# Reordering the steps of two attention stages and moving the mask preparation from VectorE to ScalarE

### What does this kernel compute?

```python
# block 2, "masked": with biases and a mask
qm = _split_heads(q @ Wq.T + bq)
km = _split_heads(k @ Wk.T + bk)
vm = _split_heads(v @ Wv.T + bv)
scores = jnp.einsum('bnlh,bnph->bnlp', qm, km) / np.sqrt(HEAD_DIM).astype(np.float32)
scores = jnp.where(mask, scores, MASK_FILL)
attn = jax.nn.softmax(scores, axis=-1)
out = jnp.einsum('bnlp,bnph->bnlh', attn, vm)
return out.transpose(0, 2, 1, 3).reshape(B, L, D_MODEL) @ Wo.T + bo
...
# block 5, "cross": the same without biases and mask
x = x + _L0_attn_ref(_layernorm(x, axis=-1), ...)
x = x + _L0_xattn_ref(_layernorm(x, axis=-1), ctx_1024, ctx_1024, mask_BxS2_bf1, ...)
x = x + _L0_ffn_ref(_layernorm(x, axis=-1), ...)
x = x + _L1_attn_ref(_layernorm(x, axis=-1), ...)
x = x + _L1_xattn_ref(_layernorm(x, axis=-1), ctx_1024, ...)
x = x + _L1_ffn_ref(_layernorm(x, axis=-1), ...)
```

### Which lines change?

The order of the operations in a step changes on three engines, two PSUM banks swap users, and the mask preparation moves.

- TensorE: queries and keys of t+1 come directly behind the values of t-1, then the turned maxima, the output projection, the values' projection, the turned rows, and last the turned scores and the subtraction.
- Banks: the values' projection shares bank 0 with the queries, the output projection goes to bank 2. The waits follow the banks.
- VectorE: the keys are kept directly behind the maxima and their split.
- ScalarE: makes `mask` and `fill` for t+2 (two activations, in place of two VectorE operations) behind the exponentials; the turned rows are kept last instead of before the queries. VectorE keeps the copy of one mask column.

```diff
@@ -1046,12 +1046,13 @@
             mcol = sb("mcol", [P, B], U8)
             fcol = sb("fcol", [P, B])
             fnow = sb("fnow", [P, G])
+            fparts = sb("fparts", [P, 2])
 
         score_bank = [bank(f"score{u}") for u in range(UH)]
         turn_bank = [bank(f"turn{u}") for u in range(UH)]
-        y_bank = q_bank = score_bank[0]
+        q_bank = v_bank = score_bank[0]
         k_bank = xT_bank = score_bank[1]
-        v_bank = score_bank[2]
+        y_bank = score_bank[2]
         max_bank = score_bank[3]
         out_bank = turn_bank[0]
 
@@ -1062,6 +1063,7 @@
         col_loaded = signal("mask_columns_loaded")
         col_ready = signal("mask_columns_ready")
         mask_ready = signal("mask_ready")
+        fnow_ready = signal("mask_column_picked")
         bv_ready = signal("bv_spread")
         bvo_filled = signal("bvo_filled")
         bvo_ready = signal("bvo_ready")
@@ -1185,9 +1187,10 @@
                 pe.wait_ge(v_kept, upto(r, t))
                 if real(r, t + 1):
                     pe.wait_ge(xT_kept, upto(r, t + 1))
+                wait_count(pe, y_kept.sem, y_kept.at(r, t - 2))
                 wait_done(pe, mT_kept, r, t - 1)
                 if masked:
-                    pe.wait_ge(mask_ready, upto(r, t, 3))
+                    pe.wait_ge(mask_ready, upto(r, t, 2))
                     for u in range(UH):
                         pe.matmul(score_bank[u][:, :], onesb[tile(u), :], bc(fill[tile(u), t % G, :, :], [2 * HD, UH, S]),
                                   start=True, stop=False, skip_group_check=True)
@@ -1238,7 +1241,7 @@
             def output(r, t):
                 pe.wait_ge(oT_ready, upto(r, t))
                 if real(r, t + 2):
-                    pe.wait_ge(mx_ready[0], upto(r, t + 2))
+                    pe.wait_ge(mx_ready[2], upto(r, t + 2))
                 pe.wait_ge(y_kept.sem, y_kept.at(r, t))
                 for k in range(CH):
                     mm = pe.matmul(y_bank[:, 0:D], oT[:, t % 2, k * S:(k + 1) * S], wo[:, k, :], start=(k == 0), stop=(k == CH - 1))
@@ -1267,11 +1270,10 @@
             def queries(r, t):
                 pe.wait_ge(xT_kept, upto(r, t))
                 wait_done(pe, mx_ready[0], r, t - 1)
-                wait_count(pe, y_kept.sem, y_kept.at(r, t - 2))
                 project(q_bank, wq, [xT[:, t % 2, k * S:(k + 1) * S] for k in range(CH)]).then_inc(q_filled, 1)
 
             def project_values(r, t):
-                wait_done(pe, mx_ready[2], r, t - 1)
+                pe.wait_ge(q_kept, upto(r, t))
                 for k in range(CH):
                     mm = pe.matmul(v_bank[:, 0:D], cT[:, t % G, k, :], wv[:, k, :], start=(k == 0), stop=(k == CH - 1))
                 mm.then_inc(v_filled, 1)
@@ -1288,21 +1290,19 @@
                     scores(r, t)
                 if real(r, t - 1):
                     values(r, t - 1)
+                if real(r, t + 1):
+                    queries(r, t + 1)
+                    keys(r, t + 1)
+                if real(r, t):
+                    turn_max(r, t)
                 if real(r, t - 2):
                     output(r, t - 2)
                 if real(r, t + 1):
-                    keys(r, t + 1)
+                    project_values(r, t + 1)
+                if real(r, t + 2):
+                    turn_rows(r, t + 2)
                 if real(r, t):
                     turned_scores(r, t)
-                if real(r, t + 2):
-                    turn_rows(r, t + 2)
-                if real(r, t + 1):
-                    queries(r, t + 1)
-                if real(r, t):
-                    turn_max(r, t)
-                if real(r, t + 1):
-                    project_values(r, t + 1)
-                if real(r, t):
                     subtract_max(r, t)
 
             all_steps(pe, step)
@@ -1316,7 +1316,7 @@
 
                 wait_done(act, o_filled, r, t - 2)
                 if masked:
-                    act.wait_ge(mask_ready, upto(r, t, 3))
+                    act.wait_ge(fnow_ready, upto(r, t))
                 for u in range(UH):
                     act.wait_ge(turned[u], upto(r, t))
                     act.activation(pT[:, t % 2, u, :], turn_bank[u][:, :], ACT.Exp,
@@ -1355,22 +1355,35 @@
                 act.copy(v[:, t % 2, :, :].rearrange("p n (a d) -> p n a d", a=3)[:, :, 0:3:2, :],
                          v_bank[:, 0:D].rearrange("p (n i d) -> p n i d", n=CH * UH, i=2)).then_inc(v_kept, 1)
 
+            def spread_mask(r, t):
+
+                i = t % G
+                act.wait_ge(mask_loaded[i], turns(r, t) * 16)
+                wait_done(act, k_kept, r, t - G)
+                wait_done(act, scored[UH - 1], r, t - G)
+                act.activation(mask[:, i, :], mrow[:, i, :], ACT.Copy, scale=HD ** -0.5).then_inc(mask_ready, 1)
+                act.activation(fill[:, i, 0, :], mrow[:, i, :], ACT.Identity, scale=fparts[:, 0:1], bias=fparts[:, 1:2]).then_inc(mask_ready, 1)
+
             if masked:
+                act.wait_ge(col_ready, 3)
                 for k in range(CH):
                     act.copy(bv_wide[:, k, :], bc(bv[:, k:k + 1], [P, P])).then_inc(bv_ready, 1)
 
             def step(r, t):
                 if real(r, t - 1):
                     exponentials(r, t - 1)
+                if masked and real(r, t + 2):
+                    spread_mask(r, t + 2)
+                if real(r, t - 1):
                     keep_output(r, t - 1)
-                if real(r, t + 2):
-                    keep_rows(r, t + 2)
                 if real(r, t + 1):
                     keep_queries(r, t + 1)
                 if real(r, t):
                     keep_max(r, t)
                 if real(r, t + 1):
                     keep_values(r, t + 1)
+                if real(r, t + 2):
+                    keep_rows(r, t + 2)
 
             all_steps(act, step)
 
@@ -1407,22 +1420,10 @@
                 dve.tensor_tensor(rows.slot[:, t % 2, :], st.x[:, seq(r, t)], y_bank[:, 0:D], ALU.add).then_inc(y_kept.sem, 1)
                 rows.take_stats(dve, r, t, y_kept.sem, y_kept.at(r, t + 1))
 
-            def spread_mask(r, t):
-
-                i = t % G
-                dve.wait_ge(mask_loaded[i], turns(r, t) * 16)
-                wait_done(dve, k_kept, r, t - G)
-                wait_done(dve, scored[UH - 1], r, t - G)
-                dve.tensor_scalar(mask[:, i, :], mrow[:, i, :], HD ** -0.5, None, ALU.mult).then_inc(mask_ready, 1)
-                dve.wait_ge(mask_ready, upto(r, t, 3, 1))
-                dve.tensor_scalar(fill[:, i, 0, :], mask[:, i, :], -HD ** -0.5, parts[:, 0:1], ALU.add, ALU.mult).then_inc(mask_ready, 1)
-                wait_done(dve, exp_ready[UH - 1], r, t - G)
-                dve.tensor_copy(fnow[:, i:i + 1], fcol[:, seq(r, t, 1)]).then_inc(mask_ready, 1)
-
             def keep_keys(r, t):
                 dve.wait_ge(k_filled, upto(r, t))
                 if masked:
-                    dve.wait_ge(mask_ready, upto(r, t, 3))
+                    dve.wait_ge(mask_ready, upto(r, t, 2))
                     for c in range(CH):
                         done = dve.scalar_tensor_tensor(kT[:, t % 2, c, :], k_bank[:, c * S:(c + 1) * S], bk[:, c:c + 1], mask[:, t % G, :],
                                                         ALU.add, ALU.mult)
@@ -1430,6 +1431,11 @@
                     done = dve.tensor_scalar(kT[:, t % 2, :, :].rearrange("p c k -> p (c k)"), k_bank[:, 0:D], HD ** -0.5, None, ALU.mult)
                 done.then_inc(k_kept, 1)
 
+            def pick_column(r, t):
+
+                wait_done(dve, exp_ready[UH - 1], r, t - G)
+                dve.tensor_copy(fnow[:, t % G:t % G + 1], fcol[:, seq(r, t, 1)]).then_inc(fnow_ready, 1)
+
             def recips(r, t):
 
                 dve.wait_ge(o_kept, upto(r, t))
@@ -1445,22 +1451,26 @@
             if masked:
                 dve.wait_ge(col_loaded, 16)
                 dve.tensor_scalar(fcol[:, :], mcol[:, :], -MASK_FILL, MASK_FILL, ALU.mult, ALU.add).then_inc(col_ready, 1)
+                dve.tensor_scalar(fparts[:, 0:1], parts[:, :], HD ** -0.5, None, ALU.mult).then_inc(col_ready, 1)
+                dve.tensor_scalar(fparts[:, 1:2], parts[:, :], -HD ** -0.5, None, ALU.mult).then_inc(col_ready, 1)
                 dve.wait_ge(bvo_filled, 1)
                 dve.tensor_tensor(bvo[:, :], turn_bank[1][:, 0:D], bo[:, :], ALU.add).then_inc(bvo_ready, 1)
+
+                dve.wait_ge(col_ready, 3)
 
             def step(r, t):
                 if real(r, t):
                     for u in range(UH):
                         row_max(r, t, u)
                     split_max(r, t)
+                if real(r, t + 1):
+                    keep_keys(r, t + 1)
                 if real(r, t + 3):
                     normalise(r, t + 3)
                 if masked and real(r, t + 2):
-                    spread_mask(r, t + 2)
+                    pick_column(r, t + 2)
                 if real(r, t - 2):
                     add_rows(r, t - 2)
```

(2 more changed lines are left out.)

### What does the profiler show before the change?

One profiled execution on the slowest core, in us unless ns is written; L12 is line 12 of the kernel. 1 busy time (PEld: TensorE's weight loads), 2 busy tenths in 40 slices (PEclk: granted clock), 3 DMA queues, 4 the chain that ended last, 5 costly groups with the idle time before them and its releaser, 6 DMA issues. The chain is left out here.

```text
span 3043.0 us, 58731 instructions
## 1 busy us (share of the span) xinstructions
PE 2416.0 (79%) x20358; PEld 1632.4 (54%) x20359; DVE 1536.5 (50%) x3597; ACT 1012.1 (33%) x2226; POOL 789.7 (26%) x1073
## 2 busy tenths in 40 slices
PE   4888988787884656988889878886999740699997
PEld 2555555555662333666666655555666540466665
DVE  3554444566666886555555544444666442122222
ACT  2444444444443443223332222222444300122222
POOL 2433334211111222222222221221111107222222
PEclk9898888999997878888787889998999855899999
DMA  3000000100000001000000000000000282222222
GB/s 95 1 0 0 0 0 1 59 15 13 12 9 18 0 0 37 1 0 0 0 0 0 0 17 0 0 0 17 15 12 13 75 274 92 49 45 45 46 46 35
DMA packets 74173, 79.19 MB, mean 26 GB/s; under 512 B 13424, under 2 KB 69104, under 8 KB 74096
## 3 DMA queue, kind: packets, MB, share of 16 engines
q1 hardware_dynamic: 54032, 54.47, 5.9%
q0 software_dynamic: 13296, 17.77, 3.5%
q10 hardware_dynamic: 6768, 5.92, 0.6%
HBM read 46.67 MB, written 31.46 MB: 26 GB/s over the span
## 5 line engine op out<-in xcount | busy, mean ns | idle before, releaser
L2692 POOL DMA_INDIRECT out<-tile_result,tile_home x71 | 110.5, 1557 | 325.6 <-DVE tile_result L2794 320.6
L1850 POOL TENSOR_TENSOR perf_f<-perf_f,perf_floor 128x512 f32<-128x512 f32 x128 | 133.1, 1040 | 226.4 <-ACT perf_f L2022 226.4
L1914 PE MATMUL perf_wide_bank<-weights_odd,perf_qk 128*128 128x512 f32 x256 | 163.4, 738 | 4.2 <-DVE perf_f L2083 3.6
L2769 DVE TENSOR_TENSOR tile_y<-tile_silu,tile_up_bank 128x512 f32<-128x512 f32 x71 | 48.8, 688 | 230.1 <-PE tile_up_bank L2717 230.1
L2022 ACT ACTIVATE perf_f<-perf_f 128x512 f32<-128x512 f32 x128 | 80.6, 630 | 236.4 <-DVE perf_f L2083 236.4
L835 ACT ACTIVATE self_sc<-self_wide_bank,self_mx 128x96 f32<-128x96 f32 x512 | 132.3, 360 | 78.3 <-DVE self_mx L941 78.2
L1385 DVE TENSOR_REDUCE mask_mx<-mask_score_bank 128x4 f32<-128x512 f32 x128 | 79.5, 683 | 113.4 <-PE mask_score_bank L1197 113.4
L2717 PE MATMUL tile_gate_bank<-moe_w,tile_xT 128*128 x284 | 135.5, 600 | 0.4 <-issue 0.4
L2079 DVE TENSOR_REDUCE perf_mx<-perf_wide_bank 128x8 f32<-128x512 f32 x128 | 87.9, 687 | 93.3 <-PE perf_wide_bank L1914 91.1
L2733 PE MATMUL tile_res_bank<-moe_w,tile_yT 128*128 x568 | 134.2, 379 | 0.0
L2717 PE MATMUL tile_up_bank<-moe_w,tile_xT 128*128 x284 | 133.9, 594 | 0.0
(11 more groups left out here) (376 smaller groups left out, 5825.7 us busy)
## 6 DMA issues: line engine op xcount, KB each, us to landing
slot_x<-moe_unused SPq DMA_DIRECT2D x1, 9159.0 KB, 43.5
tile_rows<-slot_x SPq DMA_DIRECT2D x71, 129.0 KB, 2.1
moe_w<-in_moe_w SPq DMA_DIRECT2D x8, 1024.0 KB, 13.9
stream<-in_x SPq DMA_DIRECT2D x4, 1024.0 KB, 13.9
mask_cT<-in_ctxT SPq DMA_DIRECT2D x32, 128.0 KB, 2.1
cross_cT<-in_ctxT SPq DMA_DIRECT2D x32, 128.0 KB, 2.1
out<-stream ACTq DMA_DIRECT2D x1, 4096.0 KB, 21.3
moe_w<-in_moe_w SPq DMA_DIRECT2D x8, 512.0 KB, 12.3
```

The costliest lines, as they stand in the source:

```text
L1850: pool.tensor_tensor(flat, flat, bc(floor[:, :], [P, HH * NF]), ALU.add).then_inc(f_ready.sem, 1)
L1914: pe.matmul(wide.bank(u)[:, :], qk[:, w, c, t * S:(t + 1) * S], omega[:, :], start=True, stop=True).then_inc(wide.filled(u), 1)
L2692: pool.indirect_dma_start(out, bass.IndirectOffsetOnAxis(home[:, t.slot:t.slot + 1], 0), res[:, t.slot, :], None, compute_op=ALU.add).then ...
```

### How long did it take before?

| what | value |
|---|---|
| median of three runs | 3049.47 us |
| the profiled execution | 3044.79 us, span 3043.0 us |
| TensorE busy (matmul) | 2416.0 us, 79% of the span |
| VectorE busy | 1536.5 us, 50% |
| ScalarE busy | 1012.1 us, 33% |
| GpSimd busy | 789.7 us, 26% |
| one row maximum (L1385), 4 in a step | 683 ns |
| masked stage, first to last row maximum | 570.5 to 919.8 us |

### What did the forecast say?

TensorE and its waits were taken to bound both stages. Savings of 61 us masked and 18 us cross, 79 less 5 for pipeline ends and a late exponential, gave 3049 - 74 = 2975 us, 8 in 10 between 2950 and 3004.

### Faster or slower?

New time over old: 0.9721, so faster.

The kernel took 2957.14 us in the median of four runs (2950.28 to 2974.78), against 3045.51 us of the kernel before in as many runs. The ratio is 0.9721, with a 95% interval of 0.9658 to 0.9783: 2.8% faster. The profiled execution took 2950.28 us, its span is 2948.5 us. It is 94.5 us shorter than the profiled span of before.

The account below looks back on a forecast made before the run.

Parts of the forecast that it names:

- What bounds the stages: Masked and cross stages: TensorE and its waits bound both; VectorE and ScalarE, about 7.5 and 4.9 us per masked step, do not.
- no new wait longer than 0.2 us: TensorE in both stages: the new order was said to bring no new wait above 0.2 us.
- The mask forms: VectorE, masked step: the change takes them and the added rows from in front of the kept keys; no separate size given.
- The turned scores last: TensorE's order: with other moved work, leaves more than a microsecond of TensorE work behind each ScalarE copy.
- The values kept last: Cross step: the rest of TensorE's 0.80 us idle, beyond 0.29 to 0.35 us for the keys, goes to these values.
- TensorE's busy time: Both stages: 9.15 us of a masked step and 8.80 us of a cross step, kept in the forecast steps.
- 0.25 us of idle: TensorE, both stages: idle left per step, giving 9.40 us for a masked and 9.05 us for a cross step.
- 61 and 18: Savings in us of masked and cross stage: 32 steps times 1.92 and 0.55 us, 79 us in all.
- The 5 us taken off for the pipelines' ends: Whole kernel: 5 us deducted from the 79 us saving for the pipelines' ends and a late exponential.
- The other side: Both stages: denser work drops the clock to 0.83, steps 11.3 and 10.9 us, time about 3090 us; slower by over 1%: 0.02.

### Why was the prediction right, and where its sum was off?

The forecast was 2975 us, in a range of 2950 to 3004 us; the kernel took 2957.14 us.

**What bounds the stages.** It was said that TensorE and its waits bound both stages. The traces agree: VectorE's and ScalarE's busy time hardly matters, for the two mask forms (the operations that prepare the mask, `mask` and `fill`) can be put back on VectorE and the kernel still takes 2956.27 us, the masked stage 284.9 us as with the whole change.

**The main cause.** The kernel before let TensorE stand in every masked step 0.97 us before it turned the rows, since VectorE kept the keys only behind the mask forms and the added rows, and 0.78 us before it subtracted the maxima, since only one projection separated their turn from their use; a cross step had smaller waits of the same kind. The change puts independent matmuls between each result and its use, and lets VectorE keep the keys as its first work behind the maxima. The masked stage fell from 349.3 to 284.9 us and the cross stage from 299.5 to 273.3 us, 90.6 of the 94.5 us by which the profiled spans differ, and TensorE's idle time in the two fell from 89.0 to 17.0 us. The prediction saw no new wait longer than 0.2 us, and none appeared in the steady steps of either stage.

**Both parts are needed together.** The change has two parts: TensorE's new order, and VectorE keeping the keys first with the mask forms on ScalarE. The prediction summed their effects without asking what each does alone. With TensorE's order alone (the swapped banks and the later copy of the turned rows on ScalarE with it) the kernel took 3019.74 us against 3050.83 of before, and the cross stage even grew to 305.0 us: VectorE waited 1.39 us for the output projection that TensorE had moved behind the keys, and the keys behind it in VectorE's list came late, so TensorE waited 1.29 us in a masked and 0.91 us in a cross step. With VectorE's and ScalarE's part alone it took 3024.52 us; the wait for the keys went, and the 0.78 us for the maxima stayed. The two alone shorten the stages by 48.8 us in sum, together by 90.6.

**The mask forms.** The prediction counted their leaving VectorE among the things that take work from in front of the keys. Once the keys come first, this is worth nothing: 284.9 us for the masked stage with them on either engine. What it would be worth with the keys at their old place was not run by itself.

**The turned scores last.** The prediction said that more than a microsecond of TensorE work would lie behind each copy of ScalarE. With the turned scores put back ahead of the turned maxima the stages took 291.5 and 282.8 us, 16.1 us more, because TensorE then waited 0.49 to 0.58 us for the copy of the turned rows. So this place carries about a sixth of the gain.

**The values kept last.** The prediction put the cross step's 0.80 us of idle, less the 0.3 us for the keys, down to the values that ScalarE kept last. The rows show less: in the kernel before, the subtraction of one such step ends at 2203.77 us and the scores start at 2203.88, 0.11 us of idle. From start to start it is 0.51 us there and 0.22 us after the change. What makes up the rest of the idle time was not taken apart.

**The size.** The sum's mis-sized term is TensorE's busy time. It was held constant, at 9.15 us in a masked and 8.80 us in a cross step, and 0.25 us of idle was added to each. Busy time fell instead, from 9.14 to 8.80 us in a masked and from 8.90 to 8.60 us in a cross step (the 8.80 us had been read from 40 us of the stage, which lay below its mean). The idle time that remained was 0.34 and 0.16 us, 0.25 on average as assumed. So the steps came to 9.13 and 8.76 us rather than 9.40 and 9.05, and the two stages saved 64.4 and 26.2 us and not 61 and 18. That 61 comes near 64.4 is in part luck: idle time in the masked stage fell by only 54.4 us, since the forecast took one step of 11.32 us for the mean of 11.21 and 32 steps for the 31 of the stretch, and left 0.25 us of idle where 0.34 stayed, and the 9.9 us of busy time made up for it. The 5 us taken off for the pipelines' ends were not lost either: outside the two stages the span changed by -3.9 us. The time still lay in the range, as these errors were small beside the idle time that was removed.

**The other side.** It was feared that the denser work would lose the clock, down to the 0.83 of a self stage. It did not: both stages were granted 1.00, the 2.4 GHz level, before and after, with TensorE busy for 96% and 98% of the time after. By the Trainium skill ("TensorE: Matmul & The Clock Gate", Part 1, What's actually happening) the gate rests throttled and activity of the array lifts it; the trace agrees in that the fuller stages kept their clock. Busy time alone does not tell the clock here, though: the self stage was granted 0.83 with TensorE busy for 44.76 of 50 us. Why was not looked into.

### What carries over to other kernels?

In a software pipeline over engines that each work through a list in order, draw for every result the time from its end to its use, and put the work that depends on nothing new into the shortest of these gaps. Then look at the engine on the other side: an operation that has become late on one engine holds up all that stands behind it in another's list, so the two lists are to be changed together. Work moved off an engine that had slack where it stood bought nothing here.

### What did the runs show of the hardware that was not expected?

A wait of TensorE costs a little more than its idle time in the records. In the kernel before, the values' projection (723.21 us) lasts 1.08 us and TensorE then waits 0.78 us for the turned maxima, until 725.07 us. These are rows of that kernel:

```profile
723.21 1.08 PE L1276 MATMUL mask_score_bank<-weights_odd,mask_cT 128*128 128x256 f32 x4
...
725.59 0.40 PE L1192 MATMUL mask_score_bank<-mask_fill,mask_onesb 32*128 32x512 bf16 x4
...
726.81 1.08 PE L1230 MATMUL mask_turn_bank<-mask_pT,mask_v 128*32 128x128 f32 x24
...
728.28 1.05 PE L1234 MATMUL mask_turn_bank<-mask_pT,mask_ones 128*32 128x256 f32 x16
...
731.21 1.15 PE L1207 MATMUL mask_turn_bank<-mask_qT,mask_kT 32*128 32x256 f32 x16
```

After the change the same four matmuls start at 730.73 us and the next work at 731.59 us, 0.86 us later, although their own length is still 1.03 us: their end overlaps the next start. The Trainium skill ("TensorE: Matmul & The Clock Gate", Part 2, Step-by-step: what each phase is for) says that the drain of one matmul overlaps the fill of the next, so only a matmul with nothing behind it shows its drain; the rows here agree. The matmuls' ends are modelled in the profile, so the start times are the firmer evidence.

Taken from start to start, a masked step can be added up. The turned scores gave way to the next work after 2.12 us (731.21 to 733.33) and do so after 0.97 us now. The values' projection did after 1.86 us and does after 0.86, the subtraction after 0.52 and now 0.22. Only the matmuls that weight the values grew, from 1.47 to 1.78 us, as TensorE now reaches them sooner behind the start of the exponentials. That is 1.15 + 1.00 + 0.30 - 0.31 = 2.14 us, against 2.08 us by which the mean step fell. The two large waits thus cost 2.15 us, of which the records show 0.97 + 0.78 = 1.75 us as idle. The other 0.40 us lie in the recorded length of the work before them, about as much as the 0.34 us by which the busy time of a masked step fell.
